# Zero fills on SyncE's queue with one shared set of sorted rows, and preparation projections issued kind by kind over four batches

### What is the reference?

```python
# block 1: hidden = layernorm(x); B = 8, S = 512, H = 128, D = 32
k = causal_dwconv(hidden @ Wk.T, ckw, ckb)
v = causal_dwconv(hidden @ Wv.T, cvw, cvb)
q = causal_dwconv(hidden @ Wq.T, cqw, cqb)
alpha = (sigmoid(hidden @ aW.T + ab) * 0.1).mean(-1)
eta   = (sigmoid(hidden @ eW.T + eb) * 0.9 + 0.05).mean(-1)
theta = (softplus(hidden @ tW.T + tb) * 0.1).mean(-1)
# a chunked recurrence over 8 chunks of 64 makes `retrieved` from these
out = rms_norm(retrieved @ Wo.T) * norm_g * (hidden @ gW.T + gb)
# blocks 2 and 4: each of 4096 tokens goes to 2 of 8 experts,
#   down_e(silu(gate_e x) * up_e x), weighted and added up
# block 3: state-space scan with 16 states
```

### What does the change do?

The two sets of DRAM buffers (one for each expert block) become one set, used by both. The zero fills, now two, are issued by SyncE behind the loads of `x`, no longer by ScalarE. `xT` gets room for all eight batches (in `big[2]`). TensorE does transposes and gate products for four batches, then the projections, with the kind as the outer and the batch as the inner loop; ScalarE evicts each of the first three kinds when it is done. The two-round hardware loops over the halves are written out.

```diff
-        xT = carve("xT", [P, 2, SEQ])
+        xT = big[2][:, :].rearrange("p (u n) -> p u n", u=BATCH)
@@ prep_sync
+            sync.wait_ge(sg("zeros_ready"), 1)
+            for h in range(2):
+                sync.dma_start(rows_d[0][h].rearrange("(s p) c -> p s c", p=P),
+                               zeros[:, None, :].broadcast_to([P, SHARE_SLOTS[h], H])).then_inc(sg("zeroed"), 16)
@@ prep_tensor
-            pe.sem_inc(sg("xT_free"), 2)
-            with pe.Fori(0, GROUPS) as g:
+            for g in range(GROUPS):
                 for b4 in range(B4):
...
-                        i = nc.tensor.matmul(bank[:, GB, j * H:(j + 1) * H], xT[:, b4 % 2, j * P:(j + 1) * P],
+                        i = nc.tensor.matmul(bank[:, GB, j * H:(j + 1) * H], xT[:, u, j * P:(j + 1) * P],
                                              gw_n[:, :], start=True, stop=True)
                     i.then_inc(sg("gt_done"), 1)
-                    if b4 == 0:
-                        pe.wait_ge(sg("kinds_free"), g + 1)
-                    for kind in range(6):
+                pe.wait_ge(sg("kinds_free"), g + 1)
+                for kind in range(6):
+                    for b4 in range(B4):
                         i = nc.tensor.matmul(bank[D * b4:D * b4 + D, 2 + kind, :], par("proj", kind * D, kind * D + D),
-                                             xT[:, b4 % 2, :], start=True, stop=True)
-                    i.then_inc(sg("xT_free"), 1)
+                                             xT[:, g * B4 + b4, :], start=True, stop=True)
+                    i.then_inc(sg("kind_done"), 1)
@@ prep_scalar
-            act.wait_ge(sg("zeros_ready"), 1)
-            for n in range(2):
-                for h in range(2):
-                    act.dma_start(rows_d[n][h].rearrange("(s p) c -> p s c", p=P),
-                                  zeros[:, None, :].broadcast_to([P, SHARE_SLOTS[h], H])).then_inc(sg("zeroed"), 16)
-            with act.Fori(0, GROUPS) as g:
+            for g in range(GROUPS):
                 for b4 in range(B4):
                     u = g * B4 + b4
                     act.wait_ge(sg("xn_free"), u + 3)
-                    act.wait_ge(sg("xT_free"), u + 1)
-                    nc.scalar.activation(xT[:, b4 % 2, :], bank[:, TB, :], ACT.Identity).then_inc(sg("xT_ready"), 1)
-                act.wait_ge(sg("xT_free"), g * B4 + B4 + 2)
+                    nc.scalar.activation(xT[:, u, :], bank[:, TB, :], ACT.Identity).then_inc(sg("xT_ready"), 1)
                 act.wait_ge(sg("pre_free"), g + 1)
                 for kind in range(3):
+                    act.wait_ge(sg("kind_done"), 6 * g + kind + 1)
                     i = nc.scalar.activation(pre[:, kind, 3:3 + SEQ], bank[:, 2 + kind, :], ACT.Identity)
                 i.then_inc(sg("pre_ready"), 1)
+                act.wait_ge(sg("kind_done"), 6 * g + 6)
@@ buffers, and the scatter that waits for them
-        in_dram = lambda name: [[nc.dram_tensor(f"{name}{n}{h}", (SHARE_SLOTS[h] * P, H), F32).ap()
-                                 for h in range(2)] for n in range(2)]
-        rows_d, made_d = in_dram("sorted_rows"), in_dram("made_rows")
+        in_dram = lambda name: [nc.dram_tensor(f"{name}{h}", (SHARE_SLOTS[h] * P, H), F32).ap() for h in range(2)]
+        rows_d, made_d = [in_dram("sorted_rows")] * 2, [in_dram("made_rows")] * 2
-            pool.wait_ge(sg("zeroed"), 16 * 4)
+            if n == 0:
+                pool.wait_ge(sg("zeroed"), 16 * 2)
```

### What did one profiled run look like?

The page is one execution under the profiler, slowest core; times in us unless marked ns, Lnnn a source line. Parts: engine busy times, 40 slices in busy tenths (PEclk is TensorE's granted clock), DMA queues, the critical chain, the costliest instruction groups (busy, mean ns, idle before and its releaser), DMA issues.

```text
span 1223.1 us, 16078 instructions
## 1 busy us (share of the span) xinstructions
PE 807.9 (66%) x3624; PEld 437.7 (36%) x3625; DVE 743.8 (61%) x2094; ACT 556.6 (46%) x1283; POOL 564.8 (46%) x616
## 2 busy tenths in 40 slices
PE   0379558881685999962663888888882224999910
PEld 0123135541553566641220233333322222666610
DVE  2134778867563233356774999999987861333364
ACT  0020512134621455543666666666665422555572
POOL 1010033415337713617740767666666377507254
PEclk9999855565599899995777999999995556999965
DMA  9900000000001423431100000000000012325222
GB/s 302 279 0 1 0 1 1 0 1 0 0 20 57 123 86 88 132 129 57 27 7 0 0 1 0 0 0 0 0 0 1 5 43 86 117 70 129 85 78 77
DMA packets 80126, 61.26 MB, mean 50 GB/s; under 512 B 5712, under 2 KB 75344, under 8 KB 79440
## 3 DMA queue, kind: packets, MB, share of 16 engines
q1 hardware_dynamic: 51056, 29.93, 8.2%
q0 software_dynamic: 8192, 16.79, 4.9%
q10 hardware_dynamic: 20832, 14.03, 3.6%
HBM read 29.27 MB, written 31.46 MB: 50 GB/s over the span
## 4 chain that ended last, share of the span: by engine, by line
PE 37%; POOL 20%; DVE 16%; issue 15%; ACT 6%; ACTq 3%; DMA 2%; DVEq 0%; POOLq 0%; SPq 0%
PE bank L1224 12%; PE bank L1242 6%; POOL big L1096 5%; POOL sorted_rows L1083 5%; DVE scratch L1549 4%; PE bank L342 4%; POOL rstd L182 3%; POOL scratch L1622 3%; PE bank L1234 3%; ACTq L375 3%; DVE scratch L1575 2%; PE bank L1219 2%; ACT big L869 1%; DVE st L156 1%; PE bank L1640 1%
## 5 line engine op out<-in xcount | busy, mean ns | idle before, releaser
L1622 POOL TENSOR_TENSOR scratch<-scratch 128x512 f32<-128x512 f32 x128 | 162.6, 1270 | 111.2 <-DVE scratch L1549 107.8
L1096 POOL DMA_INDIRECT big<-made_rows,row_of x128 | 125.6, 981 | 181.2 <-DMA made_rows<-scratch 140.4
L1278 DVE TENSOR_TENSOR scratch<-scratch,bank 128x256 f32<-128x256 f32 x160 | 67.3, 421 | 207.5 <-ACT scratch L1260 207.5
L1640 PE MATMUL bank<-scratch,pk 128*128 128x512 f32 x256 | 149.8, 668 | 34.7 <-POOL scratch L1622 24.0
L1224 PE MATMUL bank<-experts_up,scratch 128*128 x320 | 168.9, 610 | 0.0
L1083 POOL DMA_INDIRECT sorted_rows<-big,row_of x128 | 123.6, 966 | 80.8 <-issue 37.8
L1549 DVE TENSOR_TENSOR_SCAN scratch<-bank,scratch 128x512 f32<-128x512 f32 x128 | 155.3, 1214 | 0.5
L182 POOL TENSOR_TENSOR rstd<-var,pow_c 128x4 f32<-128x4 f32 (+1 forms) x73 | 83.9, 1149 | 140.8 <-DVE var L167 107.8
L1260 ACT ACTIVATE scratch<-bank 128x256 f32<-128x256 f32 x160 | 61.3, 383 | 97.8 <-PE bank L1224 97.8
L1598 ACT ACTIVATE scratch<-bank 128x512 f32<-128x512 f32 x128 | 76.1, 595 | 63.4 <-POOL scratch L1622 62.9
L1242 PE MATMUL bank<-experts_down,scratch 128*128 x640 | 98.8, 277 | 0.2
(11 more groups left out here) (259 smaller groups left out, 1509.4 us busy)
## 6 DMA issues: line engine op xcount, KB each, us to landing
sorted_rows<-zeros ACTq DMA_DIRECT2D x4, 2560.0 KB, 20.5
scratch<-sorted_rows SPq DMA_DIRECT2D x40, 256.0 KB
made_rows<-scratch SPq DMA_DIRECT2D x40, 256.0 KB, 2.2
experts_up<-up ACTq DMA_DIRECT2D x1, 2304.0 KB, 9.0
xres<-x SPq DMA_DIRECT2D x4, 512.0 KB, 9.0
sorted_rows<-big,row_of POOLq DMA_INDIRECT x128, 2.2
big<-made_rows,row_of POOLq DMA_INDIRECT x128, 2.5
experts_up<-up SPq DMA_DIRECT2D x1, 2048.0 KB, 8.7
```

What stands on the lines that cost most here:

```text
L1096: nc.gpsimd.indirect_dma_start(dst[k][:, t, :], None, made_d[n][h][:, :], bass.IndirectOffsetOnAxis(ap=row_of[:, k, t:t + 1], axis=0)).the ...
L1622: nc.gpsimd.tensor_tensor(yc[:, s % 4], sta[:, s % 2], cs[:, s % 2], ALU.mult).then_inc(sg("yc_ready"), 1)
L1640: nc.tensor.matmul(bank[:, Y_B, :], ident, yc[:, s % 4], start=(s == 0), stop=(s == STATE - 1)).then_inc(sg("y_summed"), 1)
```

### What were the times without the change?

| | |
|---|---|
| median of 3 runs | 1228.0 us (1227.89 to 1228.3) |
| profiled execution, own time | 1224.99 us |
| its span | 1223.1 us |
| mean granted TensorE clock | 0.805 |
| TensorE matmul busy | 807.9 us (66%) |
| VectorE busy | 743.8 us (61%) |
| ScalarE busy | 556.6 us (46%) |
| GpSimd busy | 564.8 us (46%) |
| zero fills: issues, size of each | 4, 2560.0 KB |

### Faster or slower?

Faster: a run takes 5.3% less time than it did.

The changed kernel takes 1161.93 us (median of 4 runs, 1161.57 to 1163.99) against 1227.95 us before it in the same comparison: 66.0 us less, a ratio of 0.9472 with a 95% interval of 0.9452 to 0.9491. On another chip, beside the last experiment, it took 1162.51 us, ratio 0.9485 (0.9458 to 0.9512).

The account below looks back on a forecast made before the run. ScalarE, then TensorE, was taken to bound the first 128 us. Moving the fills (34 us) and the new order (13 + 6 = 19 us) sum to 53 us, 1228 - 53 = 1175; likeliest 1176, range 1163 to 1192.

Parts of the forecast that it names:

- ScalarE stands in the fill issues, and that delays everything: Start of the kernel: with the fills off ScalarE's queue, the first copy runs at about 16.2 instead of 50.2, 34 us.
- Passes on four different quarters of the columns overlap: Projections on TensorE: four quarters in turn give 0.11 to 0.13 us per pass, 48 passes about 6 us instead of 21.
- The new order shortens the two halves of the preparation by 19 us: Both halves: the first takes 27 us instead of 40, the second about 31 instead of 37; 13 + 6 = 19 us.
- VectorE binds a batch: Batches without projections between them: each is bound by VectorE at about 3.5 to 4 us, at a lower clock.
- The second half falls only from 37 to about 31 us, since the convolutions hold its last transpose: Second half: the first convolution, 7.8 us on VectorE, sits ahead of the last normalisation; the gain is 6 us.
- If only the overlap fails, the time is about 1195: Projections: if quarters do not overlap but the rest holds, about 1195 us; no chance of its own was given.
- The rival that the fills on SyncE saturate the DMA engines and delay the loads: Start: fills saturate DMA until about 43 us, holding up input or expert loads; part of the slower case, chance 0.02 for slower.
- the forecast 16.2: Start of the kernel: ScalarE has issued the expert loads by 14.8, so its first copy can run at about 16.2 us.
- The 1235 us: Strongest way to end slower: loads held up by the fills and quarters not overlapping, about 1235 us; slower had chance 0.02.

Follow-up runs that it names:

- the last experiment: The changed kernel with two sets of DRAM buffers again, so four fills of 2560 KB, all issued by SyncE behind the loads: 1163.16 us, ratio 0.9484.

### Why was the prediction right in its mechanisms and short in its size?

The prediction gave 1176 us with a range from 1163 to 1192; the kernel takes 1161.93 us, 1.1 us below that range. The two mechanisms are the ones that it named, and they are the cause of the gain, in about equal parts. ScalarE no longer stands 33.79 us in the issues of the zero fills: with the fills alone changed the kernel took 1195.26 us beside 1224.33 for the kernel before, and its preparation ended 33.2 us earlier. And the projections write four quarters of the columns in turn, with the rest of the new order: another 33 us, of which the alternation of the quarters alone is 21.

**ScalarE stands in the fill issues, and that delays everything: predicted 34 us, right.** ScalarE issued four fills of 2560 KB and could not do its first copy until 50.20 us; with the fills on SyncE it starts at 16.84. With only the fills changed and the old order of the projections kept, the kernel took 1195.26 us, and the evictions ended 33.2 us earlier (127.75 to 94.55); by the times it is 29 us, 26 to 35 by the interval of the ratio. It is the move that brings this. With the new order but the two fills back on ScalarE the kernel took 1178.91 us, 17 us more; with four fills on SyncE it took 1163.16 us beside 1162.51 us for two. So sharing one set of buffers, which halves the fills, shortens ScalarE's stand as long as ScalarE issues them (17.12 us for two, 33.79 for four) and brings nothing measurable once SyncE does.

The Trainium skill, "DMA: Bandwidth & Descriptors", section "Issuing engines are not separate DMA queues", says that starting DMAs from several engines only saves the sequencer's time for the issue, "which is usually small relative to the DMA itself". The first half of that agrees with these runs: the fills moved and only the engine that waits changed. The second does not hold here, and the measurement decides: the issues of four fills took 33.79 us on ScalarE and 35.31 us on SyncE, about as long as the transfer itself. Four fills of 2560 KB take 36 us, an estimate, at the 290 GB/s that the DMA engines moved from 34 to 47 us of the kernel before.

**Passes on four different quarters of the columns overlap: predicted 0.11 to 0.13 us a pass, right.** It was 0.111 us against 0.44 for passes on one quarter, read beforehand from two halves that cost 0.23. In each step of 0.43 us one weight load was issued before, and now four are. This is the main cause of the order's gain: with the 48 passes kept in one block but ordered so that twelve in a row write the same quarter, the block takes 17.05 and 16.56 us instead of 5.36 and 7.12, and the kernel 1182.75 us, 20.8 us more (23 by the ratios). The Trainium skill, "TensorEngine Tiling (Array Packing)", section "Theoretical Speedup", gives up to 4x where a dimension is 32 or less; by that rule, the trace agrees, with 0.44 / 0.111 = 4.0.

**The new order shortens the two halves of the preparation by 19 us: this is the step that was mis-sized; they became 30 us shorter.** From the first copy of a half to the first of the next the traces have 40.0 and 19.2 us, where the prediction put 27. Its terms were about 14 us for four batches, 6 for the block and 7 for what follows it. They measure 11.6 (16.84 to 28.41), 5.3 and 2.3 us (33.77 to 36.06). The largest miss, 4.7 us, is the evictions: each of the first three kinds is evicted as soon as it is done, so those and the sigmoid's table load lie under the projections, and only four evictions stay behind. The sum counted them in full, although the diff has the new wait per kind. It also kept, from the kernel before, a table load of 1.28 us in front of the next copy, which the changed kernel no longer has. A batch took 3.1 us (23.52 to 26.61) instead of 3.5 to 4: in this execution the gate products took 1.16 us from the second batch on, their length at full clock, where the prediction had allowed for a lower one. That VectorE binds a batch holds only there (its chain runs through VectorE's work from 19.60 to 25.87). In the kernel with the later convolution the gate products of the first half took 2.08 us, a batch 3.6 us, and the chain alternates between TensorE and ScalarE with no piece of VectorE.

**The second half falls only from 37 to about 31 us, since the convolutions hold its last transpose: mechanism right, 28.3 us measured (36.06 to 64.37).** VectorE does 7.8 us of convolutions ahead of the last normalisation, and TensorE is idle for 5.88 us before the last transpose. Why the half is 3 us shorter than forecast was not taken apart. With the convolutions behind that normalisation the kernel took 1155.52 us, 6.4 us less, and from the first copy of its second half to the last eviction its trace has 20.9 instead of 28.3 us; so this wait is what the change gave back: 4 to 6 us of time, by ratio and by median.

**"If only the overlap fails, the time is about 1195": too high.** That gave the gathering of the projections into one block no worth of its own. The kernel with the block but twelve passes in a row on each quarter took 1182.75 us, 12.5 us less than the kernel with only the fills moved (1195.26 us). It still had some overlap where the quarter changed: 33.6 us for its two blocks instead of about 42, an estimate from 0.44 us a pass, so without any the time would be about 1191. Of the 12.5 us, the traces place 6.8 before the end of the evictions (94.55 against 87.74), 4.4 of it in what stands between the last projection of the first half and the next copy (6.7 against 2.3 us). The rest lies behind, where both kernels have the same instructions: in the trace with only the fills moved 16 passes of the means took 5.35 us, against 3.65 in the other and in the kernel before. That is the clock of one execution, so only the 6.8 us are shown to be the work of the block.

**The rival that the fills on SyncE saturate the DMA engines and delay the loads: it happened, but cost only about 0.6 us.** The DMA engines were saturated until about 37 us. `x` was still in time: ScalarE, which waits for it, issued the first expert load at 13.90 us, against 13.84 before. But its issue of the second took 1.10 us instead of 0.45, and 0.88 to 1.13 us in every kernel with the fills on SyncE, against 0.45 in both with the fills on ScalarE. These 0.65 us are what the first copy, at 16.84 us, is later than the forecast 16.2. After it no engine of the chain waited for a transfer. The 1235 us given for this rival together with a failing overlap stood without a sum.

### What carries over to other kernels?

Look at who issues a large DMA, not only at when it lands: an issue that does not return at once holds its engine, and on an engine with work of its own that is time on the path (33 us of the traces here), while on an idle one it cost nothing measurable here, with two fills or with four. Matmuls of 32 output partitions should be issued so that neighbours write different quarters; that is a matter of loop order, and it quartered the cost of a pass. When such a reordering empties the engine between batches, ask in the same step what now stands in the gap (here a convolution one slot too early, 4 to 6 us), and which evictions can start before the block is done.

### What did the runs show of the hardware that was not expected?

ScalarE's queue took one fill at once and then made the engine wait. Behind two expert loads the first fill of 2560 KB was issued in about 0.5 us, the second took 16.77 us, and the next two 7.74 and 8.75 us. What the queue waits for, no run here shows.

Overlap between quarters does not need strict alternation, though alternation gives far more. With twelve passes to a quarter, two or three weight loads fell into one step of 0.43 us where the quarter changed, and a block of 48 passes took 17.05 us where 48 steps would make 21.

The same sequence of instructions ran at either level of the clock, and the record of the granted clock did not show which. In both traces of the changed kernel the third gate product of the first half took 1.16 us, and the second half began 19.2 us after the first. In the kernels with the later convolution, with four fills and with the two fills on ScalarE, whose instructions on TensorE are the same up to there in the preparation, it took 2.07 or 2.08 us, and the first half 22.8, 22.3 and 21.9 us. TensorE was idle for 0.7 us before the gate products in all of them. The busy time by stretch, first of the changed kernel and then of the one with the later convolution (stretch, length, busy time of TensorE, weight loads, VectorE, ScalarE, GpSimd with counts, granted clock, DMA share, GB/s):

```profile
20.00:30.00 10.00, 6.79 (x50) 4.30 (x53) 9.79 (x49) 2.25 (x4) 3.69 (x6) 1.00 1.03 379
...
37.00:47.00 10.00, 6.67 (x32) 5.52 (x31) 8.60 (x25) 1.20 (x2) 1.23 (x2) 0.54 0.01 3
```

```profile
20.00:30.00 10.00, 7.95 (x36) 6.93 (x40) 8.51 (x44) 1.79 (x3) 3.70 (x6) 1.00 1.04 380
```

Between 37 and 47 us the changed kernel's granted clock is 0.54, close to the level of 1.2 GHz, and its gate products take 2.07 us. The other kernel's take as long between 20 and 30 us, where its record says 1.00. So here the durations told the clock early in the trace and the record did not, and sizes of 2 to 3 us inside the preparation are better read from the times of several runs than from one trace.
